# Four moves in a two-layer cross-attention block: the context's normalisation to ScalarE, the weight step in two lumps, the statistics later, the key parts one by one

**Profile.** The page is one execution under the profiler, slowest core; times in us unless marked ns, Lnnn a source line. Parts: engine busy times, 40 slices in busy tenths (PEclk is TensorE's granted clock), DMA queues, the critical chain, the costliest instruction groups (busy, mean ns, idle before and its releaser), DMA issues.

```text
span 635.7 us, 10470 instructions
## 1 busy us (share of the span) xinstructions
PE 495.6 (78%) x3886; PEld 340.2 (54%) x3886; DVE 394.7 (62%) x1205; ACT 245.7 (39%) x534; POOL 132.0 (21%) x147
## 2 busy tenths in 40 slices
PE   0874768898898968946738699899999787778894
PEld 0552445665566735633625466566667455456653
DVE  2369546857857555587886255555555454679873
ACT  2141234545636523433632154355355234212320
POOL 2021111254452542300012012012112000021210
PEclk9997679989968966777798699999899688879997
DMA  6666947436535270040013644663563300000000
GB/s 173 123 200 185 228 85 157 107 88 129 128 66 122 62 175 2 19 98 1 1 44 96 119 108 101 139 132 98 99 123 78 66 3 1 1 7 9 14 16 14
DMA packets 42341, 54.35 MB, mean 85 GB/s; under 512 B 19068, under 2 KB 35260, under 8 KB 40718
## 3 DMA queue, kind: packets, MB, share of 16 engines
q1 hardware_dynamic: 41746, 52.63, 36.3%
q10 hardware_dynamic: 544, 1.05, 0.6%
HBM read 40.53 MB, written 12.95 MB: 84 GB/s over the span
## 4 chain that ended last, share of the span: by engine, by line
PE 42%; DVE 27%; issue 24%; ACT 4%; DMA 2%; POOL 1%; POOLq 0%; SPq 0%; ACTq 0%; DVEq 0%
PE psum L1331 8%; PE psum L1560 4%; DVE arena L959 4%; PE psum L1348 4%; PE psum L1387 3%; PE psum L1314 3%; PE psum L1369 3%; PE psum L1577 3%; PE psum L1433 3%; PE psum L1400 3%; DVE arena L963 3%; DMA arena<-in_ctx_n 2%; DVE arena L933 1%; DVE arena L950 1%; PE psum L1292 1%
## 5 line engine op out<-in xcount | busy, mean ns | idle before, releaser
L1369 PE MATMUL psum<-arena 99*112 99x375 bf16 (+1 forms) x256 | 90.7, 371 | 40.2 <-issue 21.3
L714 ACT ACTIVATE arena<-psum 125x448 f32<-125x448 f32 x192 | 94.4, 542 | 66.8 <-PE psum L1387 65.2
L963 DVE CUSTOM_DVE_ANT_0 arena<-psum,maskqk 112x375 bf16<-112x375 f32 x128 | 68.4, 545 | 52.1 <-issue 51.4
L508 POOL TENSOR_TENSOR arena<-arena 128x750 f32<-128x750 f32 (+1 forms) x32 | 34.4, 1074 | 244.0 <-ACT arena L685 244.0
L959 DVE TENSOR_REDUCE arena<-psum 112x1 f32<-112x375 f32 x128 | 65.8, 541 | 30.4 <-PE psum L1369 29.7
L1387 PEld LDWEIGHTS psum<-arena 102*125 102x125 bf16 x768 | 70.9, 148 | 15.1 <-ACT arena L714 3.5
L1387 PE MATMUL psum<-arena 102*125 102x112 bf16 x768 | 73.8, 231 | 1.7 <-ACT arena L714 1.7
L1369 PEld LDWEIGHTS psum<-arena 99*112 99x112 bf16 (+1 forms) x256 | 34.7, 139 | 71.4 <-issue 37.8
L1331 PE MATMUL psum<-arena,w_k 128*128 128x375 f32 x128 | 63.2, 629 | 1.9 <-DVE arena L933 1.9
L933 DVE SCALAR_TENSOR_TENSOR arena<-psum,b_k,arena 128x375 f32<-128x375 f32 x32 | 19.4, 607 | 65.8 <-PE psum L1331 65.6
L1400 PE MATMUL psum<-arena 125*32 125x112 f32 x1536 | 59.3, 274 | 0.0
(11 more groups left out here) (189 smaller groups left out, 743.4 us busy)
## 6 DMA issues: line engine op xcount, KB each, us to landing
k_scr<-arena SPq DMA_DIRECT2D x48, 187.5 KB, 2.7
arena<-k_scr SPq DMA_DIRECT2D x16, 562.5 KB, 6.2
arena<-k_scr SPq DMA_DIRECT2D x16, 375.0 KB, 7.8
arena<-in_ctx_n SPq DMA_DIRECT2D x8, 375.0 KB
arena<-k_scr SPq DMA_DIRECT2D x16, 187.5 KB, 8.9
arena<-in_ctx_T SPq DMA_DIRECT2D x8, 375.0 KB, 4.2
q_scr<-arena SPq DMA_DIRECT2D x48, 56.0 KB, 2.6
arena<-q_scr SPq DMA_DIRECT2D x16, 168.0 KB, 3.1
```

The lines of the kernel that those rows point to most:

```text
L508: pool.tensor_tensor(rest, whole, parts[:, 0], ALU.subtract).then_inc(s[resid], 1)
L714: act.activation(pr[k % NP], t_bank[k % 2][0:KP, 0:GROUP * SQ], ACT.Exp).then_inc(s["p_ready"], 1)
L963: dve.tensor_tensor_reduce(masked[at_bank], s_bank[at_bank][0:SQ, 0:SK], maskqk[:, :], 1.0, -2 * INF, ALU.add, ALU.max, accum_out=nmax[:, ...
L1369: pe.matmul(s_bank[at % NS][0:SQ, 0:SK], qx[i][0:rows, k, :], kx[i][0:rows, k, :], start=True, stop=True).then_inc(s["s_mm"], 1)
```

**Timings so far.**

| | before |
|---|---|
| time, median of 3 | 638.43 us (636.65 to 639.43) |
| the profiled execution: its own time / its span | 637.66 us / 635.7 us |
| busy share of the span: PE, PEld, DVE, ACT, POOL | 78%, 54%, 62%, 39%, 21% |
| one turn of layer 0, 135 to 158 us: PE, DVE, ACT busy | 19.84, 17.65, 13.11 us of 23 |
| one turn of layer 1, 386 to 408 us: PE, DVE, ACT busy | 20.61, 12.44, 11.27 us of 22 |
| DMA in the same two stretches | 115 and 114 GB/s, busy share 0.52 and 0.53 |

**Computes.**

```python
# layer 0: the context is normalised; layer 1 takes it as it is
kvn = (kv - mean(kv)) * rsqrt(var(kv) + 1e-5) * g_kv + b_kv
q, (k, v) = heads(xn @ w_q), heads(kvn @ w_kv)
attn = softmax(where(mask == 0, -1e9, (q @ k.T) * 16 ** -0.5))
out = heads_joined(attn @ v) @ w_proj + b_proj

def fp4_quant_dequant(x):          # layer 1's feed-forward, weights and activations, blocks of 16
    scale = max(max(abs(xb)) / 6, 1e-12)
    return GRID[searchsorted(MID, abs(xb / scale))] * sign(xb) * scale

x = x + tanh(g_xattn[0]) * xattn_0(layernorm(x), ctx, mask)
x = x + tanh(g_ffn[0])   * ffn_int8(layernorm(x))
x = x + tanh(g_xattn[1]) * xattn_1(layernorm(x), ctx, masks)
x = x + tanh(g_ffn[1])   * ffn_fp4(layernorm(x))
```

**Patch.**

1. ScalarE normalises the context (new item M, one instruction per third, scale 1/std and bias -mean/std). VectorE keeps N1, which now computes scale and bias for all three thirds.
2. W0, which was a maximum and three small operations in one go after the sixth PV, is split: the maximum (W0) after S5, the small operations (W3) after S7. W1 and W2 move from behind S15 to between the PV items; the last turn's list loses them.
3. C, the moments of a later context, moves from the end of the turn's list, behind OUT, to just behind D.
4. Each key part is stored and placed by itself: part 0 into three of the six row groups, part 1 into two, part 2 into one, each behind its own store. Instead of three placing transfers of 562.5, 375 and 187.5 KB there are six of 187.5 KB, and the km item comes after S5 instead of after S7.

Left out of the diff below: the new names in the list of kinds of items, the new tile `c_shift` and the new semaphore `scale_ready`.

```diff
--- before.py
+++ after.py
@@ -57,16 +57,16 @@
 
 
 ORDER = (
-    ("qh R S0 S1 K1 qm S2 V0 S3 kh V1 S4 V2 N0 T0 T1 S5 T2 T3 S6 PV0 PV1 S7 km T4 T5 S8 PV2 PV3 N1 T6 T7 S9 PV4 PV5 W0 "
-     "S10 T8 T9 S11 PV6 PV7 N2 S12 T10 T11 S13 PV8 PV9 S14 N3 PV10 PV11 E S15 W1 X0 X1 D W2 QX A G Q K0 OUT C"),
-    ("qh S0 S1 K1 qm S2 V0 S3 kh V1 S4 V2 N0 T0 T1 S5 T2 T3 S6 PV0 PV1 S7 km T4 T5 S8 PV2 PV3 T6 T7 S9 PV4 PV5 "
+    ("qh R S0 S1 K1 qm S2 V0 S3 kh V1 S4 V2 N0 T0 T1 S5 W0 km T2 T3 S6 PV0 PV1 S7 W3 T4 T5 S8 PV2 PV3 N1 T6 T7 S9 PV4 PV5 M0 "
+     "S10 T8 T9 S11 PV6 PV7 M1 W1 S12 T10 T11 S13 PV8 PV9 M2 W2 S14 PV10 PV11 E S15 X0 X1 D C QX A G Q K0 OUT"),
+    ("qh S0 S1 K1 qm S2 V0 S3 kh V1 S4 V2 N0 T0 T1 S5 km T2 T3 S6 PV0 PV1 S7 T4 T5 S8 PV2 PV3 T6 T7 S9 PV4 PV5 "
      "S10 T8 T9 S11 PV6 PV7 S12 T10 T11 S13 PV8 PV9 S14 PV10 PV11 E S15 D QX A G Q K0 OUT"),
 )
 
 
 FIRST = "X0 X1 K0 K1 QX kh Q qh R1 V0 km V1 qm V2"
-SECOND = "XR X0 X1 QX Q K0"
-LAST_TURN = "S15 W1 D W2 A G OUT NK0 NK1 I8 I9"
+SECOND = "M0 M1 M2 XR X0 X1 QX Q K0"
+LAST_TURN = "S15 D A G OUT NK0 NK1 I8 I9"
 DRAIN = (
     "T0 T1 NV0 T2 T3 I10 PV0 PV1 nkh NV1 T4 T5 I11 PV2 PV3 NV2 WT0 T6 T7 PV4 PV5 nkm WT1 T8 T9 WT2 PV6 PV7 TV WT3 T10 T11 PV8 PV9 "
     "WT4 PV10 PV11 E WT5 TS D G OUT",
@@ -77,7 +77,7 @@
 I_EARLY = 8
 LN_EXP_SET, SILU_SET = 6, 18
 LAG = {"T": -1, "PV": -1, "E": -1, "D": -1, "G": -1, "OUT": -1, "S": 0, "A": 0, "W": 0, "I": 0, "TV": 0, "TS": 0, "WT": 0, "C": 3, "R": 2, "R1": 1, "XR": 0,
-       "K1": 1, "V": 1, "kh": 1, "km": 1, "qh": 1, "qm": 1, "N": 2, "X": 2, "QX": 2, "Q": 2, "K0": 2,
+       "K1": 1, "V": 1, "kh": 1, "km": 1, "qh": 1, "qm": 1, "N": 2, "M": 2, "X": 2, "QX": 2, "Q": 2, "K0": 2,
        "NK": 0, "NV": 0, "nkh": 0, "nkm": 0}
 BANK_OF = {"Q": (1,), "K": (0, 0), "V": (1, 0, 1), "X": (0, 1), "QX": (0,)}
 OUT_BANK = 1
...
@@ -357,21 +359,28 @@
                     sp.dma_start(craw[i][0:KP, :], a["ctx_n"][n]).then_inc(craw_loaded[i], 16)
                 load_keep(l, n)
 
-            def store_keys(s, n):
-
-                for part, split in enumerate(("kh_ready", "km_ready", "kl_ready")):
-                    sp.wait_ge(s[split], n + 1)
-                    sp.dma_start(k_scr[n % NBUF, 2 - part].rearrange("(f p) n -> p f n", f=HALF),
-                                 kparts[:, part]).then_inc(s["k_stored"], 16)
-
-            def place_keys(s, n):
+            def store_key_part(s, n, part):
+
+                sp.wait_ge(s[("kh_ready", "km_ready", "kl_ready")[part]], n + 1)
+                sp.dma_start(k_scr[n % NBUF, part].rearrange("(f p) n -> p f n", f=HALF),
+                             kparts[:, part]).then_inc(s["k_stored"], 16)
+
+            def place_key_part(s, n, part):
+
 
                 i = n % NBUF
-                sp.wait_ge(s["k_stored"], (n + 1) * 48)
-                for g, run in RUNS:
-                    sp.dma_start(kx[i][HD * g:HD * (g + run)],
-                                 k_scr[i, 3 - run:3].rearrange("p (d h) n -> (p d) h n", d=HD)
-                                 ).then_inc(s["rows_loaded"][i], 16)
+                sp.wait_ge(s["k_stored"], n * 48 + (part + 1) * 16)
+                for term, (_, key_part) in enumerate(SPLIT_TERMS):
+                    if key_part == part:
+                        sp.dma_start(kx[i][HD * term:HD * (term + 1)],
+                                     k_scr[i, part].rearrange("(d h) n -> d h n", d=HD)
+                                     ).then_inc(s["rows_loaded"][i], 16)
+
+            def later_key_parts(s, n):
+
+                for part in (1, 2):
+                    store_key_part(s, n, part)
+                    place_key_part(s, n, part)
 
             def store_queries(s, n):
 
@@ -412,11 +421,12 @@
                     load_context(l, turn + 3)
                 if turn + 1 < NB:
                     store_queries(s, turn + 1)
-                    store_keys(s, turn + 1)
+                    store_key_part(s, turn + 1, 0)
                     place_queries(s, turn + 1)
                     if l == 0:
                         place_fill(s, turn + 1)
-                    place_keys(s, turn + 1)
+                    place_key_part(s, turn + 1, 0)
+                    later_key_parts(s, turn + 1)
                 elif l == 0:
 
 
@@ -446,9 +456,13 @@
                 sp.dma_start(wT1[n][:, :], a[f"ffn0_{n}"]).then_inc(ffn_w_loaded[0], 16)
             sp.wait_ge(const_rows[0], 64)
             place_fill(s, 0)
-            store_keys(s, 0)
+            store_key_part(s, 0, 0)
+            place_key_part(s, 0, 0)
+            store_key_part(s, 0, 1)
+            place_key_part(s, 0, 1)
+            store_key_part(s, 0, 2)
             store_queries(s, 0)
-            place_keys(s, 0)
+            place_key_part(s, 0, 2)
             place_queries(s, 0)
             sp.wait_ge(prologue_done, 1)
             for part in range(3):
@@ -471,8 +485,9 @@
             s = attn[1]
             sp.wait_ge(attn[0]["t_mm"], (NB - 1) * STEPS)
             constant_rows(1, 0)
-            store_keys(s, 0)
-            place_keys(s, 0)
+            store_key_part(s, 0, 0)
+            place_key_part(s, 0, 0)
+            later_key_parts(s, 0)
             store_queries(s, 0)
             place_queries(s, 0)
             sp.wait_ge(const_rows[1], 32)
@@ -622,6 +637,13 @@
 
                 root(number, x_std[:, first:end], x_tmp[:, first:end])
 
+            def normalise_context(n, c):
+
+                i = n % NBUF
+                act.wait_ge(scale_ready, n + 1)
+                act.activation(craw[i][0:KP, c * D:(c + 1) * D], craw[i][0:KP, c * D:(c + 1) * D], ACT.Identity,
+                               scale=c_r[:, c:c + 1], bias=c_shift[:, c:c + 1]).then_inc(attn[0]["ctx_normed"], 1)
+
             def load_functions(table):
 
                 act.add_instruction(mybir.InstLoadActFuncSet(name=nc.get_next_instruction_name(), act_func_set_id=table))
@@ -637,6 +659,8 @@
             act.activation(gates[:, 4:6], graw[:, 4:6], ACT.Exp, scale=-1.0).then_inc(gexp_ready, 1)
             load_functions(LN_EXP_SET)
             context_deviations(0)
+            for c in range(KC):
+                normalise_context(0, c)
             act.wait_ge(w_raw_loaded, 32)
             scale_weights(w_k, 2, D)
 
@@ -693,6 +717,8 @@
                 for kind, k, n in first_items(l):
                     if kind == "R":
                         context_deviations(k)
+                    elif kind == "M":
+                        normalise_context(n, k)
                     elif kind == "XR":
                         first_deviations(NORM["x_rest"], 2, NB)
                     elif l == 0 and n == 0 and kind == "QX":
@@ -938,18 +966,18 @@
 
                 def normalise(n, k):
 
-                    i, c = n % NBUF, k - 1
                     if k == 0:
                         if n:
                             dve.wait_ge(s["xT_mm"], n)
                         dve.tensor_scalar(xn, x[:, n, :], x_mv[:, n, 0:1], ln_r[:, n:n + 1],
                                           ALU.subtract, ALU.mult).then_inc(s["xn_ready"], 1)
-                    elif l == 0:
-                        if c == 0:
-                            newton(context_norm(n), c_r[:, :], c_std[:, :], c_mv[:, :, 1], EPS, c_nt[:, :])
-                        dve.tensor_scalar(craw[i][0:KP, c * D:(c + 1) * D], craw[i][0:KP, c * D:(c + 1) * D],
-                                          c_mv[:, c, 0:1], c_r[:, c:c + 1],
-                                          ALU.subtract, ALU.mult).then_inc(s["ctx_normed"], 1)
+                    else:
+
+                        if n:
+                            dve.wait_ge(s["ctx_normed"], n * KC)
+                        newton(context_norm(n), c_r[:, :], c_std[:, :], c_mv[:, :, 1], EPS, c_nt[:, :])
+                        dve.scalar_tensor_tensor(c_shift[:, :], c_mv[:, :, 0], -1.0, c_r[:, :], ALU.mult, ALU.mult
+                                                 ).then_inc(scale_ready, 1)
 
                 def score_maximum(n, k):
 
@@ -989,6 +1017,8 @@
                         dve.wait_ge(ffn_w_loaded[1], 48)
                         chain(dve.tensor_reduce(w4_scale[:, :], w.rearrange("p (r n) -> p r n", n=BLK), AX.X, ALU.max,
                                                 apply_absolute_value=True))
+                    elif k == 3:
+
                         chain(dve.tensor_scalar(w4_scale[:, :], w4_scale[:, :], 1.0 / 6.0, 1e-12, ALU.mult, ALU.max))
                         chain(dve.reciprocal(w4_inv[:, :], w4_scale[:, :]))
                         dve.tensor_scalar(w4_inv[:, :], w4_inv[:, :], TIES_DOWN, None, ALU.mult).then_inc(w4_scaled, 1)
@@ -1022,8 +1052,7 @@
                         chain(dve.memset(b_k[at][:, :], 0.0))
                     context_moments(0)
                     mask_rows()
-                    for k in range(1, 1 + KC):
-                        normalise(0, k)
+                    normalise(0, 1)
                     dve.wait_ge(x_loaded, 16)
```

(10 more changed lines are left out.)

**Outcome.** The edit cost 4.3% of the run time.

| | before | after |
|---|---|---|
| time, median of 4 | 638.08 us | 665.51 us (663.44 to 666.98) |
| ratio after / before | | 1.0428 (1.0387 to 1.0468) |
| the profiled execution's span | 635.7 us | 661.6 us |

The change made the kernel 27.4 us slower. On the chip of the first four experiments the kernel before took 632.96 us (624.24 to 637.94), on that of the last two 633.05 us (621.32 to 639.35), with granted clocks from 0.855 to 0.895, so differences of about 1% between experiments aren't read.

A forecast was written before the change was run, and what follows sets the result against it. TensorE was taken to set the pace of both attention layers, held up by VectorE's chain in layer 0 and key rows in layer 1; 8 + 5 + 1 = 14 us, less 2.5 us, gave 627 us, range 618 to 636 us.

The forecast's parts named there:

- waits on ScalarE and for collisions: ScalarE waiting in order for the normalisation's scale, and new collisions: 2.5 us taken off the gains.
- strongest way to no gain: In-order key queue, both layers: stores behind placings, about 20 us, make S0 wait every turn; 641 us; slower had chance 0.09.
- The gain in layer 1: S0's waits for placed key rows, 10.8 us over six turns: five later waits lose 5 us, the first 1 us.
- The gain in layer 0: Normalisation and statistics leave VectorE's chain: 1.3 us gained in each of six turns that normalise a context, so 8 us.
- The two VectorE waits that the prediction was built on: Layer 0, second half of a turn: TensorE stands 0.92 us for a late score-bank maximum, 0.86 us for late context normalisation.

The follow-up runs named there:

- the first four experiments: Changed kernel with one GpSimd wait added, 647.38 us; weight step put back, 650.81 us; keys put back, 654.2 us; weight step and keys put back, 626.7 us.
- the last two: Changed kernel with keys put back and one GpSimd wait added, 631.37 us; with weight step and keys put back, three placings cut into six, 661.96 us.

**Why the prediction was wrong.**

I forecast 627 us by three gains, 8 us in layer 0 from taking the context's normalisation and statistics off VectorE's chain, 5 us in layer 1's later turns and 1 us in its first from earlier key rows, less 2.5 us for waits on ScalarE and for collisions that I didn't name. The kernel took 665.5 us. Two parts of the change each cost more than the third gave back.

**The main cause in layer 0: GpSimd's weight operations hold VectorE's split of the score maximum.** The prediction did not price the weight step's move at all; that is the step that failed. At the end of a turn VectorE splits the score maximum into three bf16 parts, and TensorE waits for them. W1 and W2 moved ahead of the last scores (S15), so GpSimd's second to fourth operations of 1.5 to 1.8 us ran just then. The split's two subtractions, 0.175 us each before, took 1.57 and 1.31 us in the mean of layer 0's turns, each until the GpSimd operation beside it ended; a cast between the GpSimd operations took its 0.17 us, and reductions from PSUM kept their 0.55 us. TensorE waited 22.9 us for the split in 7 turns (1.3 us before) and, in the turn that was read in windows, ran the end of it at a granted clock of 0.59. With GpSimd made to wait until the split is done, an edit of one line, five turns of layer 0 went from 136.1 to 119.9 us in the changed kernel (665.5 to 647.4 us in all), and from 138.7 to 119.6 us where the keys were as before the change (654.2 to 631.4 us); the two times of a pair were not taken side by side, so the turns are the better measure. Before the change the same GpSimd operations lay behind the split, where VectorE stood idle or mostly read PSUM: the old place of W1 and W2 protected the chain. The Trainium skill, SBUF — State Buffer, in "SBUF: two separate sides", states that VectorE and GpSimd share a pair of SBUF ports as an exclusive lock: of a VectorE instruction with two SBUF inputs, which these subtractions are, and a GpSimd instruction that reads SBUF, whichever starts first has the pair for its whole length, and the other is blocked. The trace agrees: the first subtraction and the GpSimd operation beside it ended at 196.96 and 196.92 us.

**The second cause: key placings cut into transfers of 16 rows.** A turn's first scores (S0) wait for the key rows that are placed in SBUF from DRAM. I counted the bytes placed behind the last store (187.5 KB instead of 1125 KB) and left the rate of a transfer the same. It isn't. With the old order and only the three placings cut into six the kernel took 662.0 instead of 626.7 us, and S0's waits in six turns of layer 0 rose from 8.4 to 21.5 us. Six transfers differ from three in number and in width, which wasn't separated. Placing by parts as the change does it, with the weight step put back, took 650.8 us; by these times, from two chips, I estimate that starting earlier gives back some 11 of those 35 us. In that kernel a store issued behind a placing was waited for 6.2 and 5.3 us by the in-order queue, where a store landed in 2.8 us with the old order; this is the mechanism that the prediction named as its strongest way to no gain (641 us), right in kind and too cheap. How much of that is the order and how much the narrow transfers ahead of the store wasn't separated. The Trainium skill, SBUF — State Buffer, in "Door 1: The DMA port swizzle", states that a DMA's rate goes with the SBUF ports that its partitions reach, 4 for 16 partitions and 8 for 32, and gives 104 and 189 GB/s for transfers of 1 MiB. By its figures I estimate about 11 us for six transfers of 16 rows and about 7 us for the three. The trace agrees in direction: from the first placing's issue to S0 it was 11.7 us with six and 9.8 us with three; no run isolates the ports.

**The gain in layer 1 was not there.** S0's waits, 10.8 us in six turns before, were 10.8 us in five after. The later ones fell by 1.6 us, from 6.4 to 4.7, where I forecast 5 us, and the first, where I forecast 1 us less, rose by 1.7. Of the two kernels that differ only in how the keys are stored and placed, the one with parts waited 12.2 us in layer 1 and the other 10.4. The wait behind the first turn lost most in layer 0: S0 of layer 0's second turn waited 14.0 us instead of 5.8, and that of layer 1's second turn 6.1 instead of 4.4.

**The gain in layer 0 was real and smaller.** The two VectorE waits that the prediction was built on did fall, 0.92 to 0.42 us and 0.86 to nothing. Normalisation on ScalarE and the later statistics alone took 626.7 us, 0.9957 (0.9915 to 0.9999) of the time of the kernel before on the same chip: some 3 us, not 8. ScalarE's operation cost 0.60 us, where I took 0.38 us from a copy of the same shape out of PSUM. The fourth turn of layer 0, which ran at a granted clock of 1.00 in both traces, took 22.9 us before and 22.3 us with these two parts: 0.6 us a turn, where I had estimated 1.3 us. Three such turns in a row kept the clock of 1.00 at 22.3 to 23.1 us, where the kernel before had turns at 0.81 and 26.8 us; as its trace was taken apart from this one, no run shows how much of that the change brought.

**The losses don't add.** Against normalisation and statistics alone, the keys by parts cost 24 us and the weight step's place 27 us when each is left in alone, but by medians 626.7 + 24 + 27 would be 678 us, and the changed kernel took 665.5, beside 638.1 us for the kernel before. In the later turns of layer 0 the changed kernel has no wait at S0 at all: the keys land while TensorE stands for the split. Once GpSimd was held, S0 waited some 2 us in each of those turns.

**What to carry to other kernels.**

Before moving work onto an engine's "idle" time, list what the other engines do at that moment: here GpSimd tensor operations of 1.8 and 1.5 us made steps of 0.18 us on VectorE as long as themselves, and since these are a serial chain at the end of a turn, TensorE stood for 3.5 us of the turn. When a transfer is cut into narrower ones so that a part can start early, price the narrow transfer by its own landing and packet times, not by bytes; and in an in-order queue look at what a store now stands behind. Two late arrivals on one chain can hide each other, so undoing one part of a change can show less than its full cost.

**What the runs showed of the hardware.**

I had not expected that six key transfers of 187.5 KB (16 rows each) would take so much longer than 562.5, 375 and 187.5 KB for the same 1125 KB: the packets of equal size took 1.47 instead of 0.97 us. And a wait of 3.50 us at the end of a turn, in a stretch where TensorE was busy for 1.03 of 4.80 us, was followed by 6.1 us at a granted clock of 0.59: four float32 matmuls of K took 2.73 us there and 1.43 us at a clock of 1.00. Turns of 27.4 us with that wait became turns of about 24 us without it, though S0 then waited 1.6 to 2.3 us more in each, so the wait cost more than its own length.
